# Two last stages of a layer kernel in one block, with weights prepared inside other stages

## What was changed

The causal and the dense stage become one block. The dense stage has hardly any buffers of its own any more: its token buffers, hidden buffers and banks are those of the causal stage, and its waits name the last causal use. Each engine's program of a stage becomes an object that can be emitted up to a step, and every engine emits the last causal steps and the first dense steps in turn. The raw dense weights are loaded during the causal stage, W1 at its start and W2 into the same buffer later, and are split at fixed steps of the causal program. The causal weights are loaded at the start of the expert stage and multiplied and split behind its last tile; the buffer for that comes from the expert stage, where the output of the silu is now written to the buffer of the gated product, so that silu waits for the transposes of two tiles before. The shared stage now loads its tokens into the buffer of the low part, of which there are two. Cut to its core:

```diff
+        yield s
+    with eng.Fori(first // width, last // width) as i:
+        for p in range(width):
+            body(lambda lag: Step(i + (p - lag) // width, (p - lag) % width, width))
+    yield last - 1
...
+class Program:
+
+
+    def __init__(self, emitted):
+        self.emitted, self.at = emitted, -1
+
+    def upto(self, step):
+        while self.at < step:
+            self.at = next(self.emitted)
...
-        xT = s.sb("xT", [P, KD, N])
         xT_parts = [s.sb(f"xT{i}", [P, 2, KD, N], F32R) for i in range(2)]
+        xT = xT_parts[1][:, :, :, :].bitcast(F32)
...
             def load(t):
-                if t.after(CH):
-                    sp.wait_ge(q.x_lo, group(t))
-                sp.dma_start(xT[:, :, :], k.xn1T.rearrange("(k p) t -> p k t", p=P)
-                             [:, :, bass.ds(group(t) * N, N)]).then_inc(x_loaded, 16)
+                if t.after(WIDTH):
+                    sp.wait_ge(q.h2_done, t.before(CH + 1))
+                sp.dma_start(xT[:, t.slot // CH, :, :], k.xn1T.rearrange("(k p) t -> p k t", p=P)
+                             [:, :, bass.ds(group(t) * N, N)]).then_inc(x_loaded[t.slot // CH], 16)
...
+def expert_tiles(nc, a, k, w_next):
...
+        w_next.take_raw(s)
...
                 sp.dma_start(k.y[bass.ds(t.index * P, P), :], y[:, t.slot, :]).then_inc(y_stored[t.slot], 16)
 
+            w_next.load(sp)
...
+            w_next.multiply(pe, x_ps[:, :].rearrange("p (k d) -> p k d", k=KD))
...
-                    act.wait_ge(q.gated_ready, t.before(2))
-                act.activation(act_h[:, i, :], h1_ps[:, i, :], ACT.Silu).then_inc(q.act_ready, 1)
+                    act.wait_ge(q.g_turned, t.before(2))
+                act.activation(gated[:, i, :], h1_ps[:, i, :], ACT.Silu).then_inc(q.act_ready, 1)
...
                      lambda at: run(at, (6, x_hi), (7, silu), (8, copy_gated)))
+            w_next.round(act, x_ps[:, :].rearrange("p (k d) -> p k d", k=KD))
...
+            w_next.remainder(dve, k, x_ps[:, :].rearrange("p (k d) -> p k d", k=KD))
...
+class CausalWeights:
+
+
+
+
+    def __init__(self, a, s):
+        self.qk = [s.sb(f"qk{i}", [P, KD, D], F32R) for i in range(2)]
+        self.gate = [s.sb(f"gate{i}", [P, KD, D], F32R) for i in range(2)]
+        self.ctxT = [s.sb(f"ctxT{i}", [P, KD, B * EVEN], F32R) for i in range(2)]
+        self.half_g = s.sb("half_g", [P, 1])
+        self.neg_scale = s.sb("neg_scale", [P, 1])
+        self.a = a
+        self.loaded = s.sem("loaded")
...
+        self.loads = [
+            (self.q_w[:, :, :], a["L1_xattn_q_w"].rearrange("(k p) n -> p k n", p=P)),
+            (self.k_w[:, :, :], a["L1_xattn_k_w"].rearrange("(k p) n -> p k n", p=P)),
+            (self.gate_raw[:, :, :], a["L1_xattn_gate_w"].rearrange("(k p) n -> p k n", p=P)),
+            *((self.ctxT_raw[:, kk, :].rearrange("p (b n) -> p b n", n=EVEN)[:, :, 0:KEYS],
                a["ctxT"][kk * P:(kk + 1) * P, :, :]) for kk in range(KD)),
...
+    def load(self, sp):
+        for to, of in self.loads:
+            sp.dma_start(to, of).then_inc(self.loaded, 16)
...
+    def multiply(self, pe, qk_ps):
+        pe.wait_ge(self.loaded, 16 * len(self.loads))
+        for c in range(KD):
+            for kk in range(KD):
+                mm = pe.matmul(qk_ps[:, c, :], self.q_w[:, kk, c * P:(c + 1) * P], self.k_w[:, kk, :],
+                               start=(kk == 0 and c == 0), stop=(kk == KD - 1), skip_group_check=True)
+        mm.then_inc(self.product_done, 1)
+
+    def round(self, act, qk_ps):
+        act.wait_ge(self.loaded, 16 * len(self.loads))
+        act.activation(self.gate[0][:, :, :], self.gate_raw[:, :, :], ACT.Copy).then_inc(self.hi_ready, 1)
+        act.wait_ge(self.padded, 1)
+        act.activation(self.ctxT[0][:, :, :], self.ctxT_raw[:, :, :], ACT.Copy).then_inc(self.hi_ready, 1)
+        act.wait_ge(self.product_done, 1)
+        act.activation(self.qk[0][:, :, :], qk_ps[:, :, :], ACT.Copy).then_inc(self.qk_hi_ready, 1)
+
+    def remainder(self, dve, k, qk_ps):
+        dve.tensor_scalar(self.half_g[:, :], k.tanh_g[:, 2:3], 0.5, None, ALU.mult).then_inc(self.prepared, 1)
+        dve.wait_ge(self.hi_ready, 1)
+        dve.tensor_tensor(self.gate[1][:, :, :], self.gate_raw[:, :, :], self.gate[0][:, :, :].bitcast(F32),
+                          ALU.subtract).then_inc(self.prepared, 1)
+        dve.wait_ge(self.hi_ready, 2)
+        dve.tensor_tensor(self.ctxT[1][:, :, :], self.ctxT_raw[:, :, :], self.ctxT[0][:, :, :].bitcast(F32),
+                          ALU.subtract).then_inc(self.prepared, 1)
+        dve.wait_ge(self.qk_hi_ready, 1)
+        dve.tensor_tensor(self.qk[1][:, :, :], qk_ps[:, :, :], self.qk[0][:, :, :].bitcast(F32),
+                          ALU.subtract).then_inc(self.prepared, 1)
...
+def last_stages(nc, a, k, w, out):
+
+
+    with Scope(nc, "last") as s:
+        c = causal_attention(a, k, w, s.part("causal"))
+        d = dense_experts(a, k, c, out, s.part("dense"))
         block = s.block()
+
+
+        START = NT + 9
+        TURNS = ((START, 8), (START + 1, 9), (START + 2, 10), (START + 3, 11))
+
+        def both(causal, dense, early=()):
+            for causal_step, dense_step in (*early, *TURNS):
+                causal.upto(causal_step)
+                dense.upto(dense_step)
+            causal.upto(NT + c.DEPTH - 1)
+            dense.upto(d.STEPS - 1)
 
         @block.sync
         def _(sp):
-            for to, of in loads:
-                sp.dma_start(to, of).then_inc(loaded, 16)
+            c.load_weights(sp)
+            d.load_weights(sp, 0)
+            causal, dense = c.sync(sp), d.sync(sp)
+            causal.upto(NT - 1)
+            d.load_weights(sp, 1)
+            both(causal, dense, ((NT + 1, 0), (NT + 3, 10)))
+            c.sync_end(sp)
+            d.sync_end(sp)
 
         @block.gpsimd
         def _(pool):
-            pool.memset(ctxT[:, :, :].rearrange("p k (b n) -> p k b n", n=EVEN)[:, :, :, KEYS:EVEN], 0.0
-                        ).then_inc(padded, 1)
-            pool.memset(w.neg_scale[:, :], -D ** -0.5).then_inc(prepared, 1)
+            both(c.gpsimd(pool), d.gpsimd(pool))
 
         @block.tensor
         def _(pe):
-            pe.wait_ge(loaded, 16 * len(loads))
+            causal, dense = c.tensor(pe), d.tensor(pe)
+            causal.upto(START)
+            d.take_banks(pe)
+            both(causal, dense)
+
+        @block.scalar
+        def _(act):
+            causal, dense = c.scalar(act), d.scalar(act)
+            causal.upto(2 * POS - 1)
+            d.weights_hi(act, 0)
+            causal.upto(NT + 3)
+            d.weights_hi(act, 1)
+            both(causal, dense, ((NT + 6, 3),))
+
+        @block.vector
+        def _(dve):
+            causal, dense = c.vector(dve), d.vector(dve)
+            causal.upto(2 * POS - 1)
+            d.weights_lo(dve, 0)
+            causal.upto(NT + 3)
+            d.weights_lo(dve, 1)
...
+    W1 = c.raw[:, :].rearrange("p (e k n) -> p e k n", e=X, k=KD)
+    W2 = c.raw[:, :].rearrange("p (e n) -> p e n", e=X)
...
+    xT_parts = [part[:, 0:2 * KD * N].rearrange("p (g k n) -> p g k n", g=2, k=KD) for part in c.keysT]
+    xT = xT_parts[1].bitcast(F32)
+    x3, acc = [c.x1, c.x2], [c.y0, c.y1]
+    h = c.probs[:, :, 0:N]
+    h_parts = [[c.hT[i][:, :, :].rearrange("p i d -> p (i d)"), c.qT[i][:, :, :].rearrange("p i d -> p (i d)")]
+               for i in range(2)]
+    gates_now = s.sb("gates_now", [P, SUB * X])
+    gatesT = s.sb("gatesT", [X, N])
+    hid_ps = [c.logits_ps[:, i * BANK:(i + 1) * BANK] for i in range(2)]
+    y_ps = [c.logits_ps[:, 2 * BANK:3 * BANK], c.pT_ps[:, 0, :], c.pT_ps[:, 1, :], c.mm_ps[:, :]]
+    gates_ps = c.out_ps
...
+
+    loads = [
+        [(W1[:, 0:E, :, :], a["L1_ffn_W1"].rearrange("e (k p) n -> p e k n", p=P)),
+         (W1[:, E, :, :], a["L1_ffn_Ws1"].rearrange("(k p) n -> p k n", p=P)),
+         (b1[:, :], a["L1_ffn_b1"])],
+        [(W2[:, 0:E, :], a["L1_ffn_W2"].rearrange("e p n -> p e n")),
+         (W2[:, E, :], a["L1_ffn_Ws2"]),
+         (b2[:, :], a["L1_ffn_b2"])],
+    ]
+
+    def load_weights(sp, which):
+        if which:
+            sp.wait_ge(q.w_lo, 1)
+        for to, of in loads[which]:
+            sp.dma_start(to, of).then_inc(weights_loaded, 16)
...
+    def sync(sp):
+        def load(t):
+            g = parity(t)
+            if t.after(WIDTH):
+                sp.wait_ge(q.hid_done, hidden_count(t, -X - 1))
+                sp.wait_ge(q.added, t.before(WIDTH) * SUB)
+            elif g == 0:
+                sp.wait_ge(c.q.logits_done, 3 * POS)
+                sp.wait_ge(c.q.part1_ready, NT)
+            else:
+                sp.wait_ge(c.q.base_ready, NT)
+                sp.wait_ge(c.q.h_ready, NT)
+            for i in range(4):
+                sp.wait_ge(c.xn3T_stored[i], group(t) * 16 + 16)
+                sp.wait_ge(c.x3_stored[i], group(t) * 16 + 16)
+            sp.dma_start(xT[:, g, :, :], k.xn4T.rearrange("(k p) t -> p k t", p=P)
```

(201 more changed lines are left out.)

1329 lines of the change are left out of this document (604 added, 725 removed).

## What the kernel has to compute

```python
# expert stage: eight gated experts, two for each token
out = jax.vmap(one_expert, in_axes=(0, 0, 0, 2))(ew1, ew2, ew3, w).sum(0)
...
# causal stage
normed = _rmsnorm(hidden_states, norm_w)
v_pool = jnp.concatenate([normed, memory_state], axis=1)
q = jnp.einsum('bsh,oh->bso', normed, q_w)
k = jnp.einsum('bth,oh->bto', v_pool, k_w)
logits = jnp.einsum('bsd,btd->bst', q, k) * scale
logits = jnp.where(mask[None], logits, -jnp.inf)
attn = jax.nn.softmax(logits, axis=-1)
h_tilde = jnp.einsum('bst,bth->bsh', attn, v_pool)
alpha = jax.nn.sigmoid(jnp.einsum('bsh,oh->bso', hidden_states, gate_w) + gate_b)
return (1.0 - alpha) * hidden_states + alpha * h_tilde
...
# dense stage: eight experts and a shared one, all computed for every token
h = jax.nn.gelu(jnp.einsum('bsd,edh->bseh', x, W1) + b1, approximate=False)
y = jnp.einsum('bseh,ehd->bsed', h, W2) + b2
expert_out = jnp.einsum('bse,bsed->bsd', gate_full, y)
shared = jax.nn.gelu(x @ Ws1 + bs1, approximate=False) @ Ws2 + bs2
return expert_out + shared
```

## Baseline

| what | value |
|---|---|
| time, median of 3 runs | 1694.27 us (1686.53 to 1698.29) |
| span of the profiled execution, first to last instruction | 1678.0 us |
| mean granted TensorE clock | 0.897 |
| TensorE busy | 1388.8 us, 83% of the span |
| VectorE busy | 896.0 us, 53% |
| ScalarE busy | 630.0 us, 38% |
| GpSimd busy | 550.5 us, 33% |

### One profiled run, no edit

One profiled execution on the slowest core, in us unless ns is written; L12 is line 12 of the kernel. 1 busy time (PEld: TensorE's weight loads), 2 busy tenths in 40 slices (PEclk: granted clock), 3 DMA queues, 4 the chain that ended last, 5 costly groups with the idle time before them and its releaser, 6 DMA issues. The chain is left out here.

```text
span 1678.0 us, 29853 instructions
## 1 busy us (share of the span) xinstructions
PE 1388.8 (83%) x8304; PEld 1223.2 (73%) x8305; DVE 896.0 (53%) x2317; ACT 630.0 (38%) x1320; POOL 550.5 (33%) x915
## 2 busy tenths in 40 slices
PE   1699999971299939999999982898888897499998
PEld 1699989861288828888888861787777786488887
DVE  3577677751345452222222223476757664488787
ACT  0355455530233343232323221344434443444443
POOL 1466677764400021111111105665646431000000
PEclk7799899985599969999999995599989999799999
DMA  3112222220663111111111113112212101312120
GB/s 85 49 54 78 62 63 62 61 62 19 251 213 100 63 38 48 50 50 50 45 49 50 51 45 95 41 55 58 60 58 60 43 26 45 107 46 70 48 66 26
DMA packets 115446, 109.20 MB, mean 65 GB/s; under 512 B 30512, under 2 KB 102765, under 8 KB 115341
## 3 DMA queue, kind: packets, MB, share of 16 engines
q1 hardware_dynamic: 103261, 77.40, 15.3%
q0 software_dynamic: 12080, 30.59, 5.9%
HBM read 68.66 MB, written 38.97 MB: 64 GB/s over the span
## 5 line engine op out<-in xcount | busy, mean ns | idle before, releaser
L1341 POOL DMA_INDIRECT expert_x<-xn_scratch,expert_ids x72 | 71.1, 988 | 450.5 <-DMA expert_ids<-table_scratch 204.5
L1393 PE MATMUL expert_y_ps<-expert_w,expert_gatedT 128*128 x576 | 136.3, 380 | 1.0 <-DVE expert_y L1461 1.0
L123 PE MATMUL expert_h_ps<-expert_w_hi,expert_xT 128*128 x288 | 120.7, 419 | 0.0
L2377 DVE SCALAR_TENSOR_TENSOR dense_acc<-dense_y_ps,kept_gates,dense_acc 128x256 f32<-128x256 f32 x256 | 106.0, 476 | 20.8 <-PE dense_y_ps L125 20.3
L1465 DVE TENSOR_TENSOR expert_xT<-expert_x_ps,expert_xT 128x256 fp32r<-128x256 f32 x72 | 30.6, 425 | 159.2 <-ACT expert_xT L1423 159.2
L125 PE MATMUL expert_h_ps<-expert_w_hi,expert_xT 128*128 x288 | 114.2, 396 | 0.0
L124 PE MATMUL expert_h_ps<-expert_w_lo,expert_xT 128*128 x288 | 114.1, 396 | 0.0
L1393 PEld LDWEIGHTS expert_y_ps<-expert_w,expert_gatedT 128*128 128x128 f32 x576 | 103.8, 190 | 12.5 <-issue 1.4
L1454 DVE TENSOR_TENSOR expert_gated<-expert_h_ps,expert_act_h 128x512 f32<-128x512 f32 x72 | 49.8, 692 | 115.6 <-PE expert_h_ps L125 115.6
L123 PE MATMUL shared_h_ps<-shared_xT,shared_w 128*128 128x512 f32 x128 | 51.0, 399 | 56.2 <-DVE shared_xT L1225 56.2
L559 POOL TENSOR_TENSOR cross_shifted<-cross_masked,cross_rowmax 128x1232 f32<-128x1232 f32 x32 | 72.1, 2252 | 57.5 <-DVE cross_rowmax L908 57.3
(11 more groups left out here) (299 smaller groups left out, 4335.7 us busy)
## 6 DMA issues: line engine op xcount, KB each, us to landing
y_scratch<-expert_y SPq DMA_DIRECT2D x72, 128.0 KB, 1.9
expert_w_lo<-in_L_ffn_ew POOLq DMA_DIRECT2D x16, 512.0 KB
cross_x<-in_x SPq DMA_DIRECT2D x32, 128.0 KB, 2.2
cross_x_again<-in_x SPq DMA_DIRECT2D x32, 128.0 KB, 2.1
x_scratch<-cross_x SPq DMA_DIRECT2D x32, 128.0 KB, 1.7
xn_scratch<-cross_xn SPq DMA_DIRECT2D x32, 128.0 KB, 2.8
xn1T_scratch<-cross_xn1T SPq DMA_DIRECT2D x32, 128.0 KB, 2.7
shared_xT<-xn1T_scratch SPq DMA_DIRECT2D x8, 512.0 KB, 3.9
```

The lines of the kernel that those rows point to most:

```text
L123: pe.matmul(out, left[0], right[0], start=start, stop=False, skip_group_check=True)
L1341: pool.indirect_dma_start(out=x[:, i, :], out_offset=None, in_=k.xn[:, :], in_offset=bass.IndirectOffsetOnAxis(ap=ids[:, i:i + 1], axis=0) ...
L1393: mm = pe.matmul(y_ps[:, i, 0:D], gatedT[:, i, c * P:(c + 1) * P], w3[:, bass.ds(expert * (H0 // P * D) + c * D, D)], start=(c == 0), stop ...
L2377: ins = dve.scalar_tensor_tensor(out=acc[:, g, j, :], in0=y_ps[:, j, 0:D], scalar=k.gates[:, bass.ds(tile(t, j) * X + e, 1)], in1=so_far, ...
```

## Measured

The kernel now needs 1.2% less time.

The kernel after takes 1666.2 us (1665.4 to 1668.4), the kernel before in the same comparison 1691.1 us: a ratio of 0.988 with a 95% interval from 0.983 to 0.993. The medians differ by 25 us; the ratio stands for some 20 us, with 12 to 28 us inside its interval, and against the 1687.7 us (median of seven) that the kernel before took in the comparison of the experiments it is 21.5 us. The profiled execution of after took 1666.6 us and has a span of 1664.8 us.

What follows compares the result with a forecast made beforehand. The prediction took TensorE to bound the dense stage, its work unchanged, and TensorE to stand still at two gaps between stages. 11 + 29 - 5 = 35 us off 1694 gave 1659 us, range 1645 to 1674.

Steps and rivals of the forecast that it cites:

- the first seam: Between experts and causal stage: causal work starts some 14 us earlier, less 3 taken back, gain 11 us.
- The second seam: Between causal and dense stage: dense work begins right behind the last attention product, without the empty 26 us; gain 29 us.
- The part taken back: Between experts and causal stage: nine weight and constant transfers issued ahead of the first load of x1 cost 3 us.
- The dense weights' preparation inside the causal stage: Copies and subtractions holding up a chain through all engines, plus causal leftovers on VectorE in first dense steps: loss 5 us.
- strongest way to a slower kernel: Causal stage: each inserted preparation stalls TensorE into half clock for some 40 us, about 25 us twice; near 1712; slower 0.03.
- Double-buffered loads and the dropped buffer: In the other stages: these should change nothing.

## Afterwards

### Why the prediction was right in direction and ten to fifteen microseconds too large

The forecast was 1659 us between 1645 and 1674 us, by a gain of 35 us; the kernel took 1666.2 us, 20 to 25 us less than the kernel before. That is a gain of 1.2 to 1.5%: sure in its direction, but if less than 2% is called the same, it is the outcome to which the prediction gave 0.09. Luck had its part in how near the time came: the gap between causal and dense stage closed further than forecast, and the loss beside it was more than five times the forecast one.

The main cause of the measured gain is the first seam. With the causal weights prepared in the expert stage, and the causal and the dense stage left apart as before, the ratio to the kernel before was 0.989 (0.982 to 0.995); with the whole change it was 0.988 (0.983 to 0.993). The second seam was nearly paid for by what it took to close it: in the traces 33.4 us gained there met 26.9 us lost around it, which leaves 6.5 us, beside 10.1 us from the first seam. The distances below are between the same products in both traces; an attention tile is one of the 32 tiles of the causal stage, marked by its last product, and the turning of the gates comes behind the hidden products of the dense stage's first group.

- *The gap between experts and causal stage would shrink by 11 us* (14 less 3 for loads that stand ahead of the first load of x1). Right: attention tile 0 came 76.2 us behind the last expert product where it had come 86.3 us behind it, 10.1 us sooner. The part taken back was 4.4 us rather than 3, by the three loads of dense weights: without them in the queue it came 71.8 us behind it. The first load of x1 was issued at 1016.20 us, behind nine others, and VectorE waited for it until 1021.16. It was late by its issue: the issue of one load of dense weights ahead of it took 4.64 us, while from issue to landing it took 4.9 us, and 5.4 us without the dense weights' loads ahead. From issue to landing the loads ahead of it show no price in these two times.

- *The gap between causal and dense stage would give 29 us.* The gap itself gave more, 33.4 us: the first dense product came 0.3 us behind the last attention product, and 33.7 us before. With all causal steps ahead of the dense ones, instead of in turn with them, the first dense product still came 7.0 us behind the last attention product, so what closed the gap was for the most part that weights and tokens were ready.

- *The dense weights' preparation inside the causal stage, with causal leftovers in the first dense steps, would cost 5 us.* This is the term that was mis-sized: it measured 26.9 us, 16.9 us in the causal stage and 10.0 us in the first dense steps.

The causal stage from tile 0 to tile 31 took 343.6 us instead of 326.7, and 13.7 of these 16.9 us came from the two splits, each a copy on ScalarE and a subtraction on VectorE: with only a ninth of each split, and the same loads, it took 329.9 us. The price was read from the length of the inserted subtraction, 2.56 us. But in VectorE's program the difference that frees TensorE's bank stands behind the subtraction, and the subtraction waited 1.59 us for ScalarE's copy: the copy started at 1132.61 us, the subtraction at 1134.79, the difference at 1138.21; TensorE stood still for 3.84 us at W1 and 2.94 us at W2, and then ran for about 10 us at a granted clock near 0.50 (0.58 and 0.52 in the stretches behind them), where a matmul of 0.28 us takes 0.41 us. The prediction had named this chain, stalls that return the causal stage to half clock (0.50 in the rows), as its strongest way to a slower kernel, but with 25 us for each stall (twice 25 us on 1659 us is 1709 and not the 1712 us that it gave); measured it was about 7 us each, and it belonged into the sum and not only into the rival. The trace of the kernel before held such a price already: at attention tile 12 TensorE waits 2.11 us for the same difference, then runs at a granted clock of 0.53, and the tile takes 16.2 us where the two ahead of it take 9.9 and 10.2:

```profile
1206.26 0.58 PE L1819 MATMUL causal_out_ps<-causal_gate,causal_xn3T 128*128 128x8 f32 x4 [2.11 <-DVE causal_diff L2044]
...
1208.00:1215.00 7.00, 6.52 (x27) 6.26 (x28) 3.73 (x10) 4.09 (x12) 4.20 (x12) 0.53 0.00 0
```

In the kernel after, at W1, the granted clock was 1.00 from 1136 to 1138 us, in the stall, and 0.50 from 1140 to 1148 us, behind it.

In the first dense steps, mixed with the last causal ones, the dense products waited for causal ones (TensorE 2.85 us for the difference on VectorE) and ran partly at a granted clock of 0.50 (from 1428.6 to 1431.4 us, 0.63 us for a product that takes 0.39 us at 1.00); from the first dense product to the first turning of the gates it took 34.0 us instead of 24.0. With all causal steps ahead of the dense ones it took 24.8 us behind a gap of 7.0, and the kernel took 1662.9 us (1657.6 to 1665.6): taking turns gave nothing that was measured.

- *Double-buffered loads and the dropped buffer would change nothing.* The traces show no change that is theirs. The last expert product ended at 1003.2 us, at 1001.0 before, but 1.9 of these 2.2 us are there already at the end of cross attention, which wasn't changed (its last product ended at 396.4 us and at 394.5); from its first product to its last the shared stage took 136.3 us, and 136.5 before.

The account in the two traces: 10.1 + 33.4 - 10.0 - 16.9 - 2.2 (later end of the experts) - 1.1 (end of the dense stage) = 13.3 us. The rest of the gain lies between the profiled execution of before, with its span of 1678.0 us, and the timed ones (1686.5 to 1698.3 us, and 1679.0 to 1696.3 us over seven others). In the seven the granted TensorE clock goes with the span, from 0.899 at 1677.1 us to 0.884 at 1694.4 us; no trace shows which stretch was longer. Open too is what the causal stage still loses with a ninth of the split, 4.6 us against the kernel with the first seam alone (329.9 and 325.3).

That the splits were the lost part, and that their length was the cause, is shown by the run in which the same work was cut into 15 pieces behind 15 steps: 1653.3 us (1652.3 to 1657.7), a ratio of 0.979 (0.974 to 0.985), TensorE's clock at 1.00 in the stretch where it had been 0.58, and 330.4 us from tile 0 to tile 31.

### What to carry to other kernels

Work that is put into a full pipeline to hide it was priced here by what the operation behind it on the same engine frees, and by the granted clock that TensorE has behind the wait (0.50 for 8 us, and 1.00 before), and not only by its own length: a copy of 2.15 us and a subtraction of 2.56 us cost about 7 us, and the same work in pieces of half a microsecond almost nothing. Such a price can be looked up in the trace of before, behind a wait of the same kind (here one of 2.11 us, with a clock of 0.53 behind it). When a gap at a seam is closed, divide the trace at the same marks before and after, since of the gap's 33 us 10 us were lost again at the start of the next stage and 17 us in the stage before. A load needed first is best issued first: here three loads for the next stage ahead of it cost 4.4 us.

### What the runs showed of the hardware that was not expected

TensorE came back to a granted clock of 1.00 slowly although it was busy: in the kernel after, behind the 3.84 us stall in the causal stage, it was busy for 9.55 us of the 10 us from 1140, at a granted clock of 0.58, and behind the stall of 2.94 us for 8.48 of 10 us at 0.52. In the kernel before the clock was 0.53 from 1208 to 1215, behind a stall of 2.11 us, with TensorE busy for 6.52 of 7 us. At the start of the dense stage, without a wait between products, it had come back in some 5 us: in the kernel with the first seam alone, the first product started at 1435.84, the products behind it took 0.43 us each on the chain of waits from 1436.61 and 0.27 us at 1441.30 (granted clock 0.50 from 1436 to 1441 and 0.98 from 1441 to 1446, TensorE busy throughout). Why it took longer in the causal stage isn't shown.

```profile
1436.61 0.43 PE dense_hid_ps L124
...
1441.30 0.27 PE dense_hid_ps L123
```
